# Moving the causal masks of the diagonal tiles from GpSimd to VectorE in a macaron transformer block

### Which function is being tuned?

```python
def attn(x, Wq, Wk, Wv, Wo):                    # x: 1 x 2048 x 128
    q, k, v = heads(x, Wq), heads(x, Wk), heads(x, Wv)   # 16 heads x 64
    sim = einsum('bhid,bhjd->bhij', q, k) * 64 ** -0.5
    sim = 50 * tanh(sim / 50)
    sim = where(tril, sim, finfo.min)
    out = einsum('bhij,bhjd->bhid', softmax(sim), v)
    return out_heads_joined @ Wo.T

def ffn(x, w_up, w_down):                       # ternary weights, width 512
    h = gelu(rms_normed(x) @ ternary(w_up).T)
    return rms_normed(h) @ ternary(w_down).T

x = x + 0.5 * ffn(layernorm(x), w_up, w_down)
x = x + attn(layernorm(x), Wq, Wk, Wv, Wo)
x = x + 0.5 * ffn(layernorm(x), w_up, w_down)
```

### Which lines change?

GpSimd loses the masks and keeps the two additions of probabilities a pair and the roots. VectorE gets them: at the beginning of each round it masks all diagonal units of that round's group, each after its exponential, and then goes through the round's additions and side jobs in the old order. In the first pass the masks of group 0 come ahead of the sum of squares of the last feed-forward chunk. The operation, the tiles and the semaphore `masked` stay the same.

```diff
-            def mask(pair, u):                       # GpSimd
-                _, blocks, off = UNITS_OF[u]
-                pool.wait_ge(exp_done, pair * UNITS + u + 1)
-                if len(blocks) == 2:
-                    tile = probs[:, u % PBUF, :, :].rearrange("p a (b k) -> p a b k", k=P)[:, :, 0::TPC - 1, :]
-                    keep = causal[:, :, :].unsqueeze(2).broadcast_to([P, 2, 2, P])
-                else:
-                    tile = probs[:, u % PBUF, :, off:off + P]
-                    keep = causal[:, :, :]
-                pool.tensor_tensor(tile, tile, keep, ALU.mult).then_inc(masked, 1)
...
-            def round_of(pair, g, jobs):             # GpSimd
-                add_last(pair + g // GROUPS, g % GROUPS)
-                units = range(G * (g + 1), G * (g + 2)) if g + 1 < GROUPS or jobs is not LAST_JOBS else ()
-                for u in units[:2]:
-                    mask_unit(pair + u // UNITS, u % UNITS)
-                for u in units[2:]:
-                    mask_unit(pair + u // UNITS, u % UNITS)
...
-            for u in range(G):
-                mask_unit(0, u)
             root("rms", 0, 3)
             root("ln", 0, 3)
             for g in range(ROT):
-                round_of(0, g, FIRST_JOBS)
+                add_last(0, g)
...
+            def masks(pair, g):                      # VectorE
+                for u in range(G * g, G * (g + 1)):
+                    if u not in diag_rank:
+                        continue
+                    _, blocks, off = UNITS_OF[u]
+                    dve.wait_ge(exp_done, pair * UNITS + u + 1)
+                    if len(blocks) == 2:
+                        tile = probs[:, u % PBUF, :, :].rearrange("p a (b k) -> p a b k", k=P)[:, :, 0::TPC - 1, :]
+                        keep = causal[:, :, :].unsqueeze(2).broadcast_to([P, 2, 2, P])
+                    else:
+                        tile = probs[:, u % PBUF, :, off:off + P]
+                        keep = causal[:, :, :]
+                    dve.tensor_tensor(tile, tile, keep, ALU.mult).then_inc(masked, 1)
...
             def round_of(pair, g, jobs, base, chain, highs, order, first=False):
+                masks(pair + g // GROUPS, g % GROUPS)
                 for what in order:
...
             first_take("xa", 1)
+            masks(0, 0)
             sum_squares(0, 3)
             first_take("K", 1)
             add_probs(0, 0)
```

More of the change, by code:

```diff
@@ L893, in add_last @@
                     add_probs(pair, G * g + 2)
-            def mask_unit(pair, u):
-                if u in diag_rank:
-                    mask(pair, u)
-            def round_of(pair, g, jobs):
-                add_last(pair + g // GROUPS, g % GROUPS)
-                units = range(G * (g + 1), G * (g + 2)) if g + 1 < GROUPS or jobs is not LAST_JOBS else ()
-                for u in units[:2]:
-                    mask_unit(pair + u // UNITS, u % UNITS)
-                for u in units[2:]:
-                    mask_unit(pair + u // UNITS, u % UNITS)
             for kind, k, r in ROOTS[:ROOTS.index(("rms", 0, 3))]:
                 root(kind, k, r)
-            for u in range(G):
-                mask_unit(0, u)
             root("rms", 0, 3)
@@ L914, in _ @@
             for g in range(ROT):
-                round_of(0, g, FIRST_JOBS)
+                add_last(0, g)
             with pool.Fori(0, PAIRS - 1) as p:
                 for g in range(ROT, ROT + GROUPS):
-                    round_of(p, g, JOBS)
+                    add_last(p + g // GROUPS, g % GROUPS)
             for g in range(ROT, GROUPS):
@@ L921, in _ @@
                     root("norm", 1, 0)
-                round_of(PAIRS - 1, g, LAST_JOBS)
+                add_last(PAIRS - 1, g)
                 if g == 10:
```

### What does the profiler show before the change?

The page is one execution under the profiler, slowest core; times in us unless marked ns, Lnnn a source line. Parts: engine busy times, 40 slices in busy tenths (PEclk is TensorE's granted clock), DMA queues, the critical chain, the costliest instruction groups (busy, mean ns, idle before and its releaser), DMA issues. The chain is left out here.

```text
span 701.6 us, 13990 instructions
## 1 busy us (share of the span) xinstructions
PE 683.3 (97%) x4786; PEld 378.2 (54%) x4786; DVE 574.6 (82%) x882; ACT 599.2 (85%) x524; POOL 176.3 (25%) x143
## 2 busy tenths in 40 slices
PE   8987999999999999999999999999999999999997
PEld 7863545555555455554554555545555455545567
DVE  5867788987789688978898778968897889879885
ACT  5776799889989998989988998999898998899752
POOL 2323122411222221413141122221141314115221
PEclk9999999999999999999999999999999999999999
DMA  3000000000000000000000000000000000000002
GB/s 105 13 2 0 1 16 1 2 2 8 8 0 0 4 11 0 0 4 11 0 0 0 12 3 0 0 4 11 0 0 4 0 0 0 0 1 0 1 1 61
DMA packets 9526, 5.01 MB, mean 7 GB/s; under 512 B 672, under 2 KB 9376, under 8 KB 9504
## 3 DMA queue, kind: packets, MB, share of 16 engines
q1 hardware_dynamic: 8832, 4.20, 2.2%
q10 hardware_dynamic: 672, 0.52, 0.2%
HBM read 3.67 MB, written 1.05 MB: 7 GB/s over the span
## 5 line engine op out<-in xcount | busy, mean ns | idle before, releaser
L1123 DVE TENSOR_TENSOR psums<-psums,probs 128x1024 f32<-128x1024 f32 (+3 forms) x268 | 294.5, 1099 | 38.7 <-ACT probs L777 20.0
L756 ACT ACTIVATE clamped<-psum 128x2048 f32<-128x2048 f32 (+2 forms) x200 | 262.7, 1338 | 49.8 <-PE psum L523 46.8
L777 ACT ACTIVATE probs<-clamped 128x3072 f32<-128x3072 f32 (+3 forms) x136 | 256.0, 1917 | 11.0 <-ACT clamped L756 8.7
L545 PE MATMUL psum<-probs,V 128*64 128x512 f32 (+3 forms) x1280 | 251.7, 529 | 5.6 <-DVE V L1062 4.0
L523 PE MATMUL psum<-Qs,K 64*128 64x512 f32 (+3 forms) x1920 | 220.3, 372 | 0.0
L523 PEld LDWEIGHTS psum<-Qs,K 64*128 64x128 f32 x1920 | 161.2, 185 | 65.8 <-issue 35.5
L882 POOL TENSOR_TENSOR probs<-probs,causal 128x256 f32<-128x256 f32 (+1 forms) x96 | 108.2, 1152 | 285.7 <-ACT probs L777 285.7
L545 PEld LDWEIGHTS psum<-probs,V 128*64 128x64 f32 x1280 | 89.1, 137 | 159.0 <-issue 147.7
L889 POOL TENSOR_TENSOR psums<-psums,probs 128x1024 f32<-128x1024 f32 x16 | 38.2, 2390 | 167.1 <-DVE psums L1123 167.1
L442 PE MATMUL psum<-xaT,WT 128*64 128x512 f32 x256 | 68.7, 616 | 0.9 <-DVE xaT L1067 0.9
L1121 DVE COPY psums<-probs 128x1024 f32<-128x1024 f32 x31 | 36.0, 1161 | 11.3 <-POOL probs L882 11.1
(11 more groups left out here) (111 smaller groups left out, 433.1 us busy)
## 6 DMA issues: line engine op xcount, KB each, us to landing
X<-in_L_attn_x_dram SPq DMA_DIRECT2D x4, 256.0 KB, 5.3
out_dram<-X SPq DMA_DIRECT2D x4, 256.0 KB, 2.3
raw_qkv<-in_L_attn_Wq_dram SPq DMA_DIRECT2D x8, 64.0 KB, 1.8
raw_qkv<-in_L_attn_Wk_dram SPq DMA_DIRECT2D x8, 64.0 KB, 2.1
raw_qkv<-in_L_attn_Wv_dram SPq DMA_DIRECT2D x8, 64.0 KB, 2.0
raw_o<-in_L_attn_Wo_dram SPq DMA_DIRECT2D x8, 64.0 KB, 2.0
w_up_nat<-in_L_ffn_w_up_dram ACTq DMA_DIRECT2D x1, 256.0 KB, 4.0
w_dn_nat<-in_L_ffn_w_down_dram ACTq DMA_DIRECT2D x1, 256.0 KB, 4.8
```

The lines of the kernel that those rows point to most:

```text
L545: last = pe.matmul(o, V[:, jt, DH * a:DH * (a + 1)], probs[:, u % PBUF, a, col:col + width], start=first, stop=last_one)
L756: act.activation(clamped[:, u % CBUF:u % CBUF + n, :, off:CH], banks[:, :, :, off:CH], ACT.Tanh, scale=SCALE / SOFTCLAMP).then_inc(clamp_d ...
L777: act.activation(probs[:, u % PBUF:u % PBUF + n, :, off:CH], clamped[:, u % CBUF:u % CBUF + n, :, off:CH], ACT.Exp, scale=SOFTCLAMP).then_ ...
L1123: dve.tensor_tensor(total, total, new, ALU.add).then_inc(summed, 1)
```

### How fast was the old version?

| | before |
|---|---|
| median of 3 runs | 703.24 us (703.02 to 707.25) |
| profiled execution: time, span | 703.33 us, 701.6 us |
| granted TensorE clock | 0.998 of full speed |
| PE (TensorE matmul) busy | 683.3 us, 97% |
| ACT (ScalarE) busy | 599.2 us, 85% |
| DVE (VectorE) busy | 574.6 us, 82% |
| POOL (GpSimd) busy | 176.3 us, 25% |
| GpSimd's masks (line 882) | 96, 108.2 us, 1152 ns each |
| VectorE's additions (line 1123) | 268, 294.5 us, 1099 ns each |

### Did it help?

The edit hardly moved the run time (+0.29%).

| | before | changed |
|---|---|---|
| median | 705.64 us (20 runs, 703.02 to 707.32) | 706.81 us (20 runs, 705.41 to 709.11) |
| ratio, 95% interval | | 1.0029 (1.0016 to 1.0041) |
| profiled execution: time, span | 703.33 us, 701.6 us | 706.72 us, 705.0 us |
| DVE busy | 574.6 us | 581.4 us |
| POOL busy | 176.3 us | 68.2 us |

The changed kernel is slower by 0.29%, which is little and clear of the noise. (The medians alone stand 1.17 us apart and the means 1.92 us, 705.01 and 706.93 us; both lie in the interval.) With more runs the kernel before reads 705.64 us and not the 703.24 us of its first three: single executions of it differ by the stretches in which TensorE's clock falls to its lower level (the mean granted clock of 29 later executions was 0.990 to 0.998), and the ratio holds both kernels' mixture of them.

What follows compares the result with a forecast made beforehand. TensorE was taken to bound the loop, busy all 76.00 us of a pair. Loop (-1.5 to +2 us), start (0.6 us won) and end (about 1 us lost) summed close to zero: 702.7 us, between 699.0 and 706.5.

Steps and rivals of the forecast that it cites:

- the loop: Loop over head pairs: between -0.2 and +0.3 us a pair, -1.5 to +2 us over seven pairs.
- strongest way to slower: Each pair: VectorE takes side jobs later, TensorE waits 1 us, giving 711 us; slower by over 1% had chance 0.07.
- the first tile of that group slightly later: Loop, attention that waited for a GpSimd mask: its group's first tile may be released slightly later; no separate size.
- the subtraction that finishes K: Loop, round at 363 us: the K subtraction TensorE's next job needs starts about when it did.
- the GpSimd wait of 0.50 us: Loop: attention that waited 0.50 us for a GpSimd mask may be released slightly earlier.
- VectorE's time: Loop, each pair: masks add 5 to 6 us to VectorE; shorter additions return about 4 us at four places.
- The start: Before the loop: VectorE's masks, 1.4 us, cost less than the stretching of three additions of squares; 0.6 us won.
- The end: After the loop: three last masks stand ahead of the denominator's transpose on VectorE without idle time; about 1 us lost.
- The sum: Whole kernel: loop, start and end together close to zero, likeliest a little below the time before; within 1% chance 0.87.

### Why was the prediction wrong?

The forecast was 702.7 us, 0.1% below the 703.24 us then known, with 706.5 us as the upper bound; measured were 706.81 us and a ratio of 1.0029 (1.0016 to 1.0041). The change itself cost about 1.8 us by its stages, where -0.5 us was forecast. The other part is the base: 703.24 us was the median of three executions (703.02 to 707.25), and twenty gave 705.64 us. On the base of three, 1.8 us would have ended at 705.1 us, inside the range; the prediction had no term for this, and that the time lies beyond the bound is owed to it as much as to the loop.

**The main cause is the place of three masks.** VectorE comes to its instructions in the program's order. At the passage from one pair to the next it owes a denominator's reciprocal chain and three additions, and only behind them comes to the masks of the next pair's first group, at 367.38 us in the trace of the changed kernel. GpSimd, which had nothing else to do there, began them as soon as the exponential was done. TensorE's product with V for that group idles 1.02 us ahead of its first weight load instead of the usual 0.29 us, and since TensorE bounds the loop, the pair grows from 75.89 to 76.22 us: 2.34 us over seven pairs. With nothing changed but those masks, moved ahead of the owed additions, the pair took 75.79 us and the kernel 703.46 us (703.77 us for the kernel before beside it). The prediction's strongest way to slower had the side jobs taken later and TensorE waiting 1 us in each pair; a wait of that length came, but at the product with V, and 0.33 us of it stayed in the pair.

**The mis-sized term: the loop.** The prediction saw this wait ("the first tile of that group slightly later") and gave the loop -1.5 to +2 us, so in the middle 0.25 us. It judged the round by the subtraction that finishes K, for which TensorE's next side job waits and which comes at the same time as before (it starts 0.1 us earlier against TensorE's timeline), and set the GpSimd wait of 0.50 us that goes away against the new one. But the first tile and the later tiles of one group are not a balance: the later tiles wait behind the first. Only 0.22 us of the 0.50 us stood above the usual gap of 0.28 us, while the new wait stands 0.74 us above it. Part is caught up, as the next loads come closer together; when the group's product ends TensorE is 0.24 us behind its old timeline, and about 0.1 us more is added in small parts over the next three rounds, for which the traces show no single wait.

**VectorE's time was forecast well.** Of 5.5 us of masks a pair (44.1 us over 8) about 5 came back from shorter additions and copies, where 4 us were forecast (the prediction's own estimate, 3.52 us shrinking to 2 us at four places, makes 6): VectorE's busy time in 76 us went from 63.27 to 63.82 us. Beside GpSimd's masks three additions took 3.52 us, without them 2.14 us. The Trainium skill, "SBUF — State Buffer", section "SBUF: two separate sides", gives a reason: a two-input operation of VectorE whose inputs are both in SBUF and a GpSimd operation that reads SBUF block each other for a whole instruction. The trace agrees as far as the additions' lengths go; which of the two held the port it doesn't show. That balance, however, didn't decide the time. With the masks moved, VectorE was as busy as with the change, and the loss was gone.

**The start was right in size.** Forecast 0.6 us won by additions of squares that no longer run beside GpSimd's masks (1.76 to 0.68 us); measured 0.66 to 0.69 us up to the product with V, in all three kernels with these masks on VectorE.

**The end was forecast too dear.** About 1 us was put for three masks ahead of the last transposes on a VectorE without idle time; measured was 0.14 us in the two profiles whose clock fell in the end stage, and 0.17 us between two others where it didn't (84.54 us with VectorE's masks, 84.37 us with GpSimd's). The transpose is late by 0.7 us, but the output product that needs it stands behind a product with V on TensorE. Counted from the start of the end stage (615.59 us before, 618.85 us with the change), that product starts at 45.2 us and the output product at 47.4 us in both kernels; VectorE is done with the output's operand at 665.76 us, 0.45 us ahead of need:

```profile
662.83 0.70 DVE L1062 STREAM_TRANSPOSE den_t<-psum 128x512 f32<-128x512 f32 x1
...
665.07 0.69 DVE L1077 TENSOR_TENSOR OT<-O_out,rden 128x512 f32<-128x512 f32 x1
...
664.01 2.37 PE L545 MATMUL psum<-probs,V 128*64 128x512 f32 x16
666.21 1.03 PE L506 MATMUL psum<-OT,WoT 128*64 128x512 f32 x4
```

The rows are the changed kernel's timelines of VectorE and TensorE; before, the two products read:

```profile
660.74 2.37 PE L545 MATMUL psum<-probs,V 128*64 128x512 f32 x16
662.95 1.03 PE L506 MATMUL psum<-OT,WoT 128*64 128x512 f32 x4
```

**The sum.** The prediction's own terms (-0.6, +0.25, +1) made +0.65 us, and it still named a time below the one before. The measured terms are -0.66, +2.34 and +0.14: +1.8 us, or 0.26%, which lies within the measured interval. The profiled executions differ by 3.4 us, because the changed kernel's clock fell at 64 us and added 1.6 us there. Whether that fall belongs to the change stays open: with the first pass's masks back on GpSimd the clock fell at 62 to 66 us, with all masks on VectorE and three of them earlier in the loop it did not fall there, and with the first pass's masks alone on VectorE it did; in the first two of these the start had already come 2.4 to 2.5 us late. Over many executions the mean clock was alike, 0.9945 on average in 20 of the changed kernel and 0.9947 in 29 of the kernel before, but differently spread: none of the 20 lay above 0.995, and 10 of the 29 had 0.998. The loop's loss doesn't hang on it: there the clock was at its full level in all five profiles.

### What carries over to other kernels?

When work moves from an idle engine to one that runs in order, what counts is where in its queue the consumer's first operand now stands: list what the engine still owes at the moment the old engine would have begun, and compare the end of the first piece with the first wait of the engine that bounds the kernel. Sums of busy time, contention included, can come out even and still hide this. A move of the same piece a few instructions ahead can bring the whole loss back. And for a change of this size the base needs many executions: here three and twenty of the same kernel differed by 2.4 us in the median, more than the change was worth.

### What was not expected of the hardware?

TensorE's clock fell to 1.2 GHz for a few microseconds in every profiled execution but at different places, and the cost hung on the place: 2.4 us at 42 to 46 us, 1.6 us at 64 to 67 us, as much in the end stage (86.01 against 84.37 us without a fall), nothing at 62 to 66 us in a run where TensorE afterwards waited 0.93 us instead of 2.50 us for VectorE. The same kernel before took 703.3 to 703.5 us at a mean clock of 0.998 and 707.2 to 707.5 us at 0.990. The Trainium skill, "TensorE: Matmul & The Clock Gate", section "What's actually happening", says of the clock's rise at a kernel's start that its moment varies from run to run of one kernel. No profile here shows that rise (each reads 1.00 from its first stretch on); what varies here is the place of the falls. An idle time of 2.5 us ahead of the same product was followed by a fall in two runs and by the full clock in two others.
